# A decoder of four attentions and an expert layer: last chains and first rough scores issued in the neighbouring stage

## The chip, the cores and the metric

The kernel runs on the 8 cores of one Trainium2 chip. Each core computes two of the 16 batches by itself, and no core talks to another. The time is that of the device, in microseconds (us), of the slowest core. Each core has TensorE (PE; PEld is its weight load), VectorE (DVE), ScalarE (ACT), GpSimd (POOL) and SyncE (SP), which issues most transfers. Each engine takes its own list of instructions in order and waits on semaphores where the kernel tells it to.

## What is computed

Two decoder layers in the post-norm form, for x of 16 x 256 x 128 and a context of 16 x 1601 x 128:

```python
x = _layernorm(x + _L0_attn_ref(x, ...))            # 16 heads of 8, 256 keys      stage "rope"
x = _layernorm(x + _L0_xattn_ref(x, ctx_1024, ...)) # 16 heads of 64, 1601 keys    stage "wide"
x = _layernorm(x + _L0_ffn_ref(x, ...))             # two matmuls                  end of "wide"
x = _layernorm(x + _L1_attn_ref(x, ...))            # 16 heads of 8, 256 keys      stage "chunked"
x = _layernorm(x + _L1_xattn_ref(x, ctx_1024, ...)) # 16 heads of 8, 1601 keys     stage "cross"
x = _layernorm(x + _L1_ffn_ref(x, ...))             # 8 experts, the best one kept stage "experts"
```

Each attention is softmax(q k / sqrt(d)) v, followed (not in cross) by an output projection. All stages run in this order for both batches of a core; a stage needs the x that the one ahead of it left.

## The kernel before

The two batches of a core are called batch 0 and 1. A stage of 8-wide heads (`attention8`, called for rope, chunked and cross) has 8 groups of four heads: (0,0) to (0,3) for batch 0, (1,0) to (1,3) for batch 1. The wide stage (`wide_attention`) has 16 pairs of heads, 8 for each batch. Every stage is one `nc.Block`: at its end all engines, the issuing SP too, have to be done before the next one begins.

Scores are computed twice. First the **rough scores** of a group, queries on the rows, in chunks (unit `("A", d, n)`: chunk n of the group d places ahead): 4 chunks in rope and chunked (L916 on PE, L1115 on VectorE), 32 of 400 keys in cross (L912 and L1112), 16 in wide (L1356 and L1576). VectorE takes the maximum of each chunk; two score banks are written in turn, so PE and VectorE go in step. At the last chunk the maxima become fp16 pairs (L1123, L1125). `("MT", g)` turns them on PE (L925, L1364) and VectorE puts them into the queries (L1134, L1593), so that the exponent needs no subtraction. Only then come the **turned scores** (L935; L1377 and L1378 in wide), keys on the rows, ACT's exponentials (L1023, L1478) and the weighing with the values (L948, L1390). In wide ACT also copies the high half of a pair's keys (L1496, unit `C2`), four copies ahead of the pair's first turned scores; those of pair 0 are the first thing that ACT does in the block. POOL adds up the exponentials of wide (L1544); in the last two pairs VectorE adds those of odd steps (L1638).

The rest of a batch are units in a list that every engine walks (each does its part of a unit): X turns x, Q, K, V project it, T turns values (chunked), FG finishes a group or pair (turns the weighed sums, divides), and the tail of a batch is, in rope and chunked, EO (turn), EW (output projection L972, first part of the layer norm), a square root on POOL (`root`, L1066), EN (x written, L1163); in wide FG, EW (32 matmuls L1412), root, EN, FT, FW (the feed-forward matmuls L1427), root, FN (L1620). Queries of the 8-wide stages are spread by SP with four transfers a group (L577; once per batch in chunked) into the zeroed tensor `QZ` (`queries_apart`); the second half of it, `QZ[:, 1]`, is wide's store of weighed sums and is zeroed again by POOL at the start of chunked (L1079). Chunked's operands of Q and K go through POOL (L672, L668).

Work of a later stage goes beside an earlier one (`Beside`, `besides`): wide's keys, values and context in rope, chunked's first operands in the last pairs of wide, cross's keys (K, 16 units: ACT L471 and L472, POOL L479) and values in chunked. Before the change, rough scores of a stage's first group were issued at the start of its own block, and the whole tail of batch 1 at the end of the block in a list `post`, mixed with the next stage's X and Q units:

```python
prologue = mixed([] if prologue_made else [...], besides[0])
post = [("FG", 0)] + [u for e in ends for u in e]
if beside:
    post = mixed(post, [("beside", u) for u in beside.last])
```

The order inside a group comes from `units(b, g)`: ends of the batch ahead, own setups, FG in the middle, score chunks spread between, the neighbour's units mixed in. A BankPlan gives each unit one of three shared PSUM banks in the order of the lists. POOL's first work in the chunked block is the zeroing of `QZ[:, 1]`, then of the cross values of batch 0 (L441 and L443); VectorE's after the first maxima is cutting the cross weights (W, L485 to L490).

## Time and profile before

| | |
|---|---|
| median of 3 runs | 904.43 us (903.83 to 906.34) |
| the profiled execution, its own time | 905.66 us |
| its span on the slowest core (core 6) | 903.9 us (the cores: 895.7 to 903.9) |
| PE busy | 768.7 us, 85% |
| VectorE busy | 649.7 us, 72% |
| ACT busy | 549.0 us, 61% |
| POOL busy | 409.6 us, 45% |

The stages in that execution: rope to 145 us, wide 145 to 545, chunked 545 to 631, cross 631 to 842, experts to the end. All times in the rows are counted from the start of the span. "Busy" counts the time in which an engine works on an instruction, and matmuls are pipelined, so that a busy PE is not PE at its peak. The granted clock is given as a share of 2.4 GHz.

### The profile page before, as it was taken

What the parts mean: (1) busy time and instruction counts of PE and PEld (TensorE: products, weight loads), DVE (VectorE), ACT (ScalarE), POOL (GpSimd) and SP (SyncE); (2) the same over time, 40 slices, a digit from 0 to 9 for tenths busy, and PEclk for the clock granted to TensorE, in tenths of its full rate; (3) what the DMA queues carried; (4) which work ended last, traced back from release to release, by engine and by line L of the source; (5) the groups of instructions that cost most, each with busy time, mean ns of one, the idle gap of its engine ahead of it and who ended that gap; (6) DMA issues with size and microseconds to landing.
All of it is one profiled execution on the core that took longest, in us unless ns stands there. A gap on an engine that the chain in (4) does not pass through costs nothing. (4 is left out here: it accounts for less than half of the span.)

```text
span 903.9 us, 16134 instructions; the slowest of 8 cores (895.7 to 903.9 us)
## 1 busy us (share of the span) xinstructions
PE 768.7 (85%) x5660; PEld 348.9 (39%) x5660; DVE 649.7 (72%) x1348; ACT 549.0 (61%) x1030; POOL 409.6 (45%) x353
## 2 busy tenths in 40 slices
PE   2677875899999999999989974795899999999795
PEld 1333421344444444544434551443233333332342
DVE  2666857788887888788886657786887888882344
ACT  2244663377777788688767511392177777677594
POOL 4713430466666666576666634541212235210363
PEclk9989986899999999999999985798599999999798
DMA  6010002000000000000000001100010002100000
GB/s 175 12 40 7 27 1 71 1 1 1 1 1 1 1 1 1 1 2 1 1 2 1 15 2 35 26 1 12 1 33 28 28 9 66 48 1 1 1 1 12
DMA packets 17518, 15.14 MB, mean 17 GB/s; under 512 B 4596, under 2 KB 13558, under 8 KB 17438
## 3 DMA queue, kind: packets, MB, share of 16 engines
q1 hardware_dynamic: 14800, 11.65, 4.8%
q10 hardware_dynamic: 2638, 2.46, 1.0%
q8 instruction: 45, 0.74, 0.3%
q14 instruction: 35, 0.29, 0.1%
HBM read 12.27 MB, written 0.26 MB: 14 GB/s over the span
## 5 line engine op out<-in xcount | busy, mean ns | idle before, releaser
L1544 POOL TENSOR_TENSOR wide_acc<-wide_acc,exps 128x512 f32<-128x512 f32 (+1 forms) x164 | 208.5, 1271 | 88.8 <-ACT exps L1478 77.6
L1023 ACT ACTIVATE exps<-banks 128x512 f32<-128x512 f32 (+1 forms) x272 | 154.0, 599 | 116.0 <-PE banks L935 113.5
L1576 DVE TENSOR_REDUCE wide_mpart<-banks 128x1 f32<-128x400 f32 (+1 forms) x256 | 139.1, 572 | 55.5 <-PE banks L1356 43.3
L1478 ACT ACTIVATE exps<-banks 128x512 f32<-128x512 f32 (+1 forms) x208 | 123.4, 597 | 77.4 <-PE banks L1378 66.1
L1112 DVE TENSOR_REDUCE cross_mpart<-banks 128x1 f32<-128x400 f32 (+1 forms) x256 | 132.3, 569 | 31.7 <-PE banks L912 28.1
L1390 PE MATMUL banks<-exps,values 128*64 128x256 f32 (+1 forms) x832 | 135.9, 406 | 0.0
L1377 PE MATMUL banks<-wide_Q,keys 128*128 128x256 f16 (+1 forms) x416 | 103.5, 276 | 2.6 <-issue 1.8
L1378 PE MATMUL banks<-wide_Q,wide_whole 128*128 128x256 f16 (+1 forms) x416 | 103.1, 275 | 0.0
L1356 PE MATMUL banks<-keys,wide_Q 128*128 128x400 f16 (+1 forms) x256 | 83.7, 356 | 20.1 <-DVE wide_mpart L1576 13.7
L912 PE MATMUL banks<-keys,queries_apart 128*128 128x400 f16 (+1 forms) x256 | 84.6, 365 | 13.1 <-PEq L865 9.0
L935 PE MATMUL banks<-queries_apart,keys 128*128 128x512 f16 (+1 forms) x208 | 80.1, 391 | 5.4 <-DVEq L1136 2.8
L323 DVE TENSOR_TENSOR keys<-banks,keys 64x512 f16<-64x512 f32 (+1 forms) x128 | 73.4, 573 | 14.9 <-ACTq L300 11.7
L479 POOL TENSOR_TENSOR keys<-cross_raw,cross_hi 128x512 f16<-128x512 f32 (+1 forms) x32 | 30.2, 945 | 118.3 <-ACT cross_hi L472 117.9
L299 ACT ACTIVATE keys<-banks 64x512 f16<-64x512 f32 (+1 forms) x128 | 63.9, 499 | 30.8 <-PE banks L271 29.1
L1496 ACT ACTIVATE wide_whole<-keys 64x512 f16<-64x512 f16 (+1 forms) x128 | 68.8, 537 | 6.8 <-PEq L865 4.1
L948 PE MATMUL banks<-exps,values 128*32 128x256 f32 (+1 forms) x832 | 67.7, 397 | 0.0
L1390 PEld LDWEIGHTS banks<-exps,values 128*64 128x64 f32 (+1 forms) x832 | 41.3, 135 | 43.6 <-issue 40.2
L1356 PEld LDWEIGHTS banks<-keys,wide_Q 128*128 128x128 f16 x256 | 22.3, 98 | 84.0 <-DVE wide_mpart L1576 54.9
L280 PE MATMUL banks<-wide_wv_parts,contextT 128*128 128x512 f16 (+1 forms) x156 | 45.2, 402 | 10.0 <-DVEq L1148 3.3
L1377 PEld LDWEIGHTS banks<-wide_Q,keys 128*128 128x128 f16 (+1 forms) x416 | 41.5, 100 | 28.0 <-issue 11.2
L912 PEld LDWEIGHTS banks<-keys,queries_apart 128*128 128x128 f16 x256 | 22.9, 99 | 71.0 <-DVE cross_mpart L1112 48.4
L1378 PEld LDWEIGHTS banks<-wide_Q,wide_whole 128*128 128x128 f16 (+1 forms) x416 | 41.5, 100 | 15.8 <-issue 0.5
(231 smaller groups left out, 1170.0 us busy)
## 6 DMA issues: line engine op xcount, KB each, us to landing
moe_whole<-in_moe_w SPq DMA_DIRECT2D x16, 256.0 KB, 3.1
wide_whole<-in_ctx ACTq DMA_DIRECT2D x1, 768.0 KB
wide_whole<-in_ctx SPq DMA_DIRECT2D x1, 768.0 KB
wide_whole<-in_wide_wk ACTq DMA_DIRECT2D x1, 512.0 KB, 4.3
wide_whole<-in_wide_wv ACTq DMA_DIRECT2D x1, 512.0 KB, 6.0
queries_apart<-room SPq DMA_DIRECT2D x32, 16.0 KB, 1.8
room<-in_wide_wq SPq DMA_DIRECT2D x1, 512.0 KB, 3.5
wide_wo<-in_wide_wo SPq DMA_DIRECT2D x1, 512.0 KB, 3.7
```

What stands on the lines that cost most here:

```text
L323: nc.vector.tensor_tensor(K1[o, u[1] % 4, i, a:z], M(b, u)[r, 0:z - a], K1[r, u[1] % 4, i, a:z], ALU.subtract)
L912: last = nc.tensor.matmul(out[:, 0:z - a], QZ[:, par, 4 * g + j, t * 128:t * 128 + 128], KO[:, par, g, a:z], start=True, stop=True, skip_g ...
L935: nc.tensor.matmul(psB[0:kn[kt], i], KO[:, par, g, kt * 128:kt * 128 + kn[kt]], QZ[:, par, 4 * g + 2 * i:4 * g + 2 * i + 2, :], start=True ...
L1023: nc.scalar.activation(P[0:kn[kt], (g * STEPS + s) % 8].rearrange("p j q -> p (j q)"), psB[0:kn[kt], s % 2], ACT.Exp, scale=SCALE).then_in ...
L1112: nc.vector.tensor_reduce(mpart[:, t, j, part:part + 1], k.ps[:, score_banks[ch % AB], 0:cuts[part + 1] - cuts[part]], AX.X, ALU.max).then ...
L1356: nc.tensor.matmul(k.ps[:, SCORE_BANKS[ch % AB], 0:z - a], Q1[:, p % 4, i, t * 128:t * 128 + 128], K1[:, p % 4, i, a:z], start=True, stop= ...
L1377: nc.tensor.matmul(out, K1[:, p % 4, i, ks], Q1[:, p % 4, i, :], start=True, stop=False, skip_group_check=True)
L1378: last = nc.tensor.matmul(out, K2[:, p % 2, i, ks], Q2[:, p % 4, i, :], start=False, stop=True, skip_group_check=True)
L1390: last = nc.tensor.matmul(psO[i * DQ:(i + 1) * DQ, 0:S], V[0:kn[t], t, (2 * p + i) * DQ:(2 * p + i + 1) * DQ], P[0:kn[t], (p * KT + t) % 8 ...
L1478: nc.scalar.activation(P[0:kn[t], (p * KT + t) % 8].rearrange("k i q -> k (i q)"), psB[0:kn[t], (p * KT + t) % 2], ACT.Exp, scale=SCALE).t ...
L1544: nc.gpsimd.tensor_tensor(out[0:kn[t]], out[0:kn[t]], exps_of(p, t)[0:kn[t]], ALU.add).then_inc(p_summed, 1)
L1576: nc.vector.tensor_reduce(mpart[:, t, 1 - i, part:part + 1], k.ps[:, SCORE_BANKS[ch % AB], 0:cuts[part + 1] - cuts[part]], AX.X, ALU.max). ...
```

## The change

Two things are moved, for rope, wide and chunked.

1. **The tail of batch 1** leaves the block's end and becomes units of the following stage. Rope's (FG, EO, EW, R for the root, EN) is spread over the rough scores of pair 1 in wide's first pair. Wide's (eight units) is spread over groups (0,0), (0,1) and (0,2) of chunked; the zeroing of `QZ[:, 1]` becomes a POOL unit `ZQ` behind wide's EW. Chunked's stands in group (0,0) of cross. Cross keeps its tail at its block's end.
2. **The rough scores and maxima of a stage's first group** and their MT become units (`A0`, `MT`) of the stage ahead: wide's 16 in group (1,3) of rope, chunked's 4 in the last pair of wide, cross's 32 in group (1,3) of chunked.

So that this is possible, the next stage's X and first Q go to the end of group (1,2), with the others in (1,3); EW and EN of batch 0 move a group ahead ((1,1) and (1,2)); chunked's X and Q of batch 1 come at the end of (0,2), its K, V and T in (0,3), its rough scores are planned anew; all its first-batch operands are made inside wide; cross's X and Q of batch 1 go from (0,0) to (0,1). New waits: X on a semaphore `x_done` of the stage ahead, the first A0 on the last maxima of that stage, the first weighing on its copy of the weighed sums, cross's first key part on wide's last sums. Tensors local to a stage are now cut from one buffer (`Arena`), and biases are read with a broadcast. The bodies of the units are as they were. The core of the diff:

```diff
+    groups = ([1, 2], [3], [4], [5], [6], [7], [], []) if rope else ([1, 2], [3], [], [4], [5, 6], [7], [], [])
...
-    ends = [[], [("EL",)], [], [("EN",)]] if cross else [[], [("EO",)], [("EW",)], [("EN",)]]
+    ends = [[], [("EL",)], [], [("EN",)]] if cross else [[], [("EO",)], [("EN",)], []]
+    ROOT_AT = 3 if cross else 2
...
+        if not cross and not first and g == 1:
+            u += [("EW",)]
...
+        elif first and g == 3 and chunked:
+            return mixed(u + chunks + turn, side(b, g))
...
-                for ch in range(CA):
-                    scores(0, 0, 0, ch, -1)
-                max_rows(-1, 0, ("MT", 3))
...
+    def pe_unit(pe, b, u):
+        if u[0] == "A0":
+            scores(pe, 0, 0, 0, u[1], -1)
+        elif u[0] == "MT":
+            max_rows(pe, -1, 0, u)
+        elif u[0] in ("FG", "EO", "EW"):
+            end_pe(pe, b, b * NG - 1, u)
...
+        elif u[0] == "ZQ":
+            before.read_out(pool)
+            nc.gpsimd.memset(QZ[:, 1], 0.0).then_inc(k.apart_set, 1)
...
-        return [("A", 1, c) for c in range(CA)] + u if first and p == 0 else u
+        return spread(opening, [("A", 1, c) for c in range(CA)]) + u if first and p == 0 else u
...
+            if (b, g) == (1, 2):
+                u = u + by("wide", -1, [("X",)])
+            if (b, g) == (1, 3):
+                u = by("wide", -1, [("Q", 0)]) + mixed(u + by("wide", -1, [("Q", 1), ("Q", 2)]), by("wide", -1, wide.first[:-1])) + by("wide", -1, wide.first[-1:])
...
+        def beside_wide(p):
+            if p < 7:
+                return {5: later[:2], 6: later[2:4]}.get(p, [])
+            return later[4:] + by("chunked", -1, chunked.first)
...
+        chunked_made.setups = [[], [], [], [("K", 0), ("K", 1), ("V", 0), ("V", 1), ("T", 0), ("T", 1)]]
+        tail = by("wide", NB, wide.tail)
+
+        def beside_chunked(b, g):
+            u = besides[b * NG + g]
+            if b == 0 and g < 3:
+                ends = (tail[:2] + by("chunked", -1, [("ZQ",)]), tail[2:6], tail[6:] + by("chunked", 0, [("X",), ("Q", 0), ("Q", 1)]))[g]
+                u = ends[:1] + mixed(ends[1:], u)
+            if (b, g) == (1, 2):
+                u = u + by("cross", -1, [("X",), ("Q", 0)])
+            if (b, g) == (1, 3):
+                u = mixed(u + by("cross", -1, [("Q", 1), ("Q", 2), ("Q", 3)]), by("cross", -1, cross.first[:-1])) + by("cross", -1, cross.first[-1:])
+            return u
...
+        attention8(k, cross, {"chunked": chunked}, [], lambda b, g: tail if (b, g) == (0, 0) else [],
+                   by("cross", NB, cross.tail), cross_sync, before_pool=lambda pool: context.set_values(pool, 1), also=weights)
```

Written out, TensorE's list of chunked's group (0,0) is now: wide's FG, chunks 0 and 1 of the next group, cross's W, chunks 2 and 3, wide's EW, MT, one cross key unit, two chunks, ZQ, two chunks. That of group (1,3) begins with cross's chunks 0 to 2, with nothing ahead of them but the group's own first turned scores.

## Rows read from the trace of the kernel before

**Rows 1.** Busy time by stretch: stretch and length, then each engine, granted clock, DMA.
```profile
core 6: us, PE busy (x) PEld busy (x) DVE busy (x) ACT busy (x) POOL busy (x), PEclk, DMA share, GB/s
144.60:157.00 12.40, 8.27 (x18) 1.73 (x18) 9.90 (x24) 4.29 (x8) 0.00 (x0) 0.50 0.43 130
157.00:184.70 27.70, 23.38 (x131) 10.35 (x131) 19.25 (x39) 12.81 (x23) 13.80 (x11) 0.86 0.00 1
506.00:524.10 18.10, 18.10 (x252) 9.42 (x256) 14.71 (x13) 8.15 (x14) 14.65 (x9) 1.00 0.09 18
524.10:544.80 20.70, 12.21 (x186) 10.34 (x185) 8.79 (x22) 1.86 (x4) 5.15 (x6) 0.80 0.01 1
544.80:555.90 11.10, 2.61 (x10) 0.83 (x10) 9.46 (x10) 0.00 (x0) 9.50 (x3) 0.50 0.26 71
555.90:597.60 41.70, 34.61 (x550) 19.11 (x551) 31.98 (x65) 20.48 (x40) 17.04 (x12) 0.78 0.07 14
597.60:617.70 20.10, 18.86 (x183) 9.33 (x182) 17.28 (x54) 17.70 (x36) 8.26 (x9) 1.00 0.01 2
617.70:631.60 13.90, 4.21 (x22) 2.37 (x18) 7.09 (x22) 1.11 (x3) 0.83 (x2) 0.78 0.07 19
631.60:650.40 18.80, 15.67 (x35) 3.57 (x36) 17.21 (x39) 0.00 (x0) 5.96 (x2) 0.50 0.00 1
650.40:680.40 30.00, 28.51 (x192) 9.79 (x192) 23.92 (x50) 20.23 (x37) 3.86 (x5) 0.91 0.10 25
```

**Rows 2.** Timeline, rope to wide: start, length, engine, line, operation, count, idle before.
```profile
127.01 0.60 ACT L1023 ACTIVATE exps<-banks 128x512 f32<-128x512 f32 x1 [0.16 <-issue]
...
134.88 0.44 PE L360 MATMUL banks<-identity,x 128*128 128x128 f32 x2
...
145.02 4.41 ACT L1496 ACTIVATE wide_whole<-keys 64x512 f16<-64x512 f16 x8 [4.09 <-PEq L865]
...
145.72 9.36 DVE L1576 TENSOR_REDUCE wide_mpart<-banks 128x1 f32<-128x400 f32 x16 [0.38 <-PE banks L1356]
...
157.02 0.39 PE L1377 MATMUL banks<-wide_Q,keys 128*128 128x256 f16 x1 [0.71 <-DVEq L1594]
```

**Rows 3.** Timeline, last pair of wide to the start of chunked.
```profile
513.92 1.25 DVE L1602 TENSOR_TENSOR queries_apart<-wide_oT,wide_rsum 128x256 f32<-128x256 f32 x1
...
529.23 5.46 PE L1412 MATMUL banks<-wide_wo,queries_apart 128*128 128x128 f32 x32 [2.47 <-DVEq L1603]
534.62 1.10 PE L611 MATMUL banks<-room 128*32 128x64 f32 x64
...
543.77 0.60 DVE L1620 TENSOR_SCALAR x<-wide_y,wide_mv,wide_rstd 128x128 f32<-128x128 f32 x2 [0.81 <-POOL wide_rstd L1549]
544.75 3.52 POOL L1079 MEMSET queries_apart<- 128x4096 f16 x1 [1.01 <-POOLq L1335]
...
548.20 5.65 POOL L441 MEMSET values<- 128x6656 f32 x1
548.35 5.54 DVE L1123 TENSOR_SCALAR minus_max<-chunked_mfull 128x8 f16<-128x8 f32 x1
```

**Rows 4.** Timeline inside chunked: transpose of batch 1, exponentials, POOL, batch 1's start.
```profile
561.97 0.64 PE L598 MATMUL banks<-identity,x 128*128 128x128 f32 x2
...
571.27 2.43 POOL L672 TENSOR_TENSOR room<-room 128x512 f16<-128x512 f32 x1 [4.33 <-DVEq L722]
...
572.09 0.60 ACT L1023 ACTIVATE exps<-banks 128x512 f32<-128x512 f32 x1 [3.23 <-PE banks L935]
...
586.80 0.60 ACT L1023 ACTIVATE exps<-banks 128x512 f32<-128x512 f32 x1 [1.08 <-PE banks L935]
...
597.08 0.38 PE L935 MATMUL banks<-queries_apart,room 128*128 128x512 f16 x1
```

**Rows 5.** Timeline, chunked to cross.
```profile
620.76 10.06 SPq L577 DMA_DIRECT2D queries_apart<-cross_QC  x16
...
632.19 15.49 DVE L1112 TENSOR_REDUCE cross_mpart<-banks 128x1 f32<-128x400 f32 x32 [4.98 <-PE banks L912]
...
650.27 0.61 PE L935 MATMUL banks<-queries_apart,keys 128*128 128x512 f16 x1 [1.31 <-DVEq L1136]
```

More of the change, by code:

```diff
@@ L814, in attention8 @@
[L814 to L819 removed]
+        if not cross and not first and g == 1:
+            u += [("EW",)]
+        chunks, turn = chunks_at(b * NG + g), [] if last and g == 3 else [("MT", g)]
@@ new lines, in decoder, with wide_sync @@
+        attention8(k, rope, {"wide": wide}, mixed(own, others[:early]) + by("rope", -1, rope.first), beside_rope, [],
+                   rope_sync, before_act=load_context, before_pool=rope_pool)
+        c_rope_made.close()
+        wide.allocate()
+        chunked = attention8_phase(k, c_chunked, "chunked", chunked_w, chunked_made, wide)
+        def wide_sync(sp):
+            wide.load(sp)
+            chunked_made.load(sp)
+            for g in range(chunked_made.groups):
+                chunked_made.spread(sp, 0, g)
@@ L2007, in decoder @@
+        c_chunked.close()
         experts(k, out, weights)
```

1654 lines of the change are left out of this document (889 added, 765 removed).

## The prediction

> **What bounds the kernel now.** I read the busy shares by stretch first, then the timeline across each change of stage. Inside the stages VectorE or TensorE is busy over 80% of the time. At three of the four changes of stage one engine works through a list alone while the others stand: rope to wide, wide to chunked, chunked to cross. In [rows 1] the reader is to compare columns: in 144.6 to 157.0 us ACT and POOL do almost nothing that belongs to scores, VectorE is busy 9.90 of 12.4 us, TensorE's granted clock is 0.50 (its lower level, 1.2 GHz). The same in 631.6 to 650.4 (VectorE 17.21 of 18.8, ACT 0.00, clock 0.50). From 524.1 to 555.9 nothing is above half busy except VectorE behind a memset. The fourth change (cross to experts) is not touched by the diff: its tail still closes the cross stage.
>
> **The change, part by part.** No instruction that computes goes away or is added, and the block boundaries stay. The bias read with a broadcast has the same elements, and the local tensors only lie elsewhere: nothing for both. The new semaphore waits cost what they wait for, and I count them where they fall. So every gain is from what stands beside what, and I cost it as three dates: when the wide stage, the chunked stage and the cross stage can do their first turned scores (the first matmul of the exponentials).
>
> *Rope to wide.* Before, the wide x-transpose is at 134.88, and the first turned scores at 157.02 [rows 2]; between them lie the projections, rope's tail up to 144.6, the block change (0.4 us) and 16 score chunks, 9.36 us on VectorE. After, the tail of batch 0 is one group earlier, the x-transpose ends group (1,2) and the 16 chunks stand in group (1,3), which begins near 127 (its first exponential is at 127.01 [rows 2]). TensorE's first foreign chunk waits for Q0: transpose 0.4, copy 0.4, matmul 0.7, copies 0.8, VectorE 1.4, so about 130. From there VectorE holds the pace: 9.36 (chunks), 1.39 + 0.46 (keys), 0.8 (sums of a group), 2.6 (Q1, Q2), 0.55 (maxima to fp16), 0.4 and 0.6 (turn, copy): 16.2, with 2 of gaps 148.5. Then the wait that nobody had before: the four copies of the high key parts, 4.41 us on ACT [rows 2], are still the first thing of the wide block. They lay beside the 9.36 us of chunks; now TensorE's first turned scores wait for them alone. 148.5 + 0.5 + 4.4 + 0.5 = 154, a gain of 3 us. Rope's tail (1.8 + 0.6 + 0.8 = 3.2 us of VectorE) now lies in the first pair of wide, where VectorE is busy 19.25 of 27.7 and in lockstep with TensorE over two banks [rows 1], so I charge it whole. **Rope to wide: 0**, bounds -5 (tail falls into the gaps, and 2 us more) to +5 (nothing gained, tail and a wait of 2).
>
> *End of wide.* The last pair takes in two value projections (1.10 each on TensorE), two turns (0.63), four score units (4 x 0.4) and the maxima turn (0.4), which is 5.5 us in a stretch where TensorE is busy 18.10 of 18.1 [rows 1, 3]; one key projection leaves it for the pair ahead, which is just as full. The last weighing ended at 524.1; the block now ends at 529.6 plus 1 of waits, so chunked starts at 530.5. POOL gets one 2.4 us subtraction earlier, beside its sums, which had gaps.
>
> *Chunked, first half.* At 530.5 POOL starts with the memset of the cross values as before, 5.65 us [rows 3]. The wide tail is a chain: sums turned, reciprocal 1.76, multiply, 32 matmuls 5.46, two layer norms with POOL's root in each. Alone it took from 525.7 to 544.37 (the matmuls at 529.23, the last norm at 543.77 and 0.60 long [rows 3]). Now it is spread over three groups, and has two new waits. First, in front: turned scores, exponential and copy of the weighed sums, 1.6 us, and the multiply. Then its first root stands in POOL's order behind one key part (1.16) and behind the 3.52 us memset of the other half of the queries, which itself waits for the 32 matmuls. Dates after the block's start: matmuls 6.3 to 11.7; y and maxima to 14; key part to 15.7; memset to 19.2; root 20; from the first norm to the second took 6.4 us (537.96 to 544.37), with 2.1 for the foreign work between, 28.5; x-transpose of chunked's batch 1 at 29, so 559.5. Before it was at 561.97 [rows 4]: almost nothing is gained on this date itself. What is gained is beside it: the first three groups of batch 0 (before, 555.9 to 592) and 6 of the 16 cross key units run in those 29 us; ACT needs for them 12 x 0.6 + 6 x 1.3, 15 us.
>
> How VectorE and a memset share is one term of it. The row: a 128x8 tensor_scalar, elsewhere 0.18 us, took 5.54 us and ended with the memset that had begun just ahead of it [rows 3]; a multiply of two SBUF inputs took 1.25 us instead of 0.42 beside a POOL addition. I let the multiply wait for the memset's end, 1.3 us. The Trainium skill, page "SBUF — State Buffer", section "Who interferes with whom", says that an instruction with two SBUF inputs contends only with a GpSimd instruction that reads SBUF, not with one that only writes; by that rule the multiply does not wait and the date is 28 instead of 29, the sum 1.3 us lower. No row here has such a pair, so I keep the dearer value and let the range hold both.
>
> *Chunked, from that transpose to batch 1.* Before, 561.97 to 597.08 [rows 4], 35 us, since groups, keys and maxima of four groups were still to do. After, only the operands and one group: projections and VectorE to Q1 6 us, POOL's 1.16 and 2 x 2.4 to 9.5 (2.43 for one, the first of four alike [rows 4]), two more subtractions behind a key part of 1.16 to 14.8 (the spread of the queries, 2.54 of issue and the landing, is inside that), four maxima 2.8, one key unit and the fp16 step 0.6, turn and add 1.8: 20.5, so batch 1 starts at **580** (before 597.1). VectorE has some 17 us of work in it.
>
> *Batch 1 and the cross start.* Groups (1,0) to (1,2) are set by ACT, 17.70 of 20.1 us busy [rows 1], 5.5 a group, with 8 for the first that now holds two groups' maxima. The cross transpose and Q0 close (1,2): Q0 is ready near 598.5. Then the chunks' first wait: SP's four issues and the landing, 2.5 + 1.8 us [rows 5], with all of group (1,3) behind it on TensorE, so 603. On VectorE: 32 chunks at 0.484 (15.49), values 1.8, group 0.8, Q1 to Q3 3.2: 22 with small gaps, 625; maxima, turn, add 2.7; block 0.5: **628**. Before, first turned scores are at 650.3 [rows 5]; there 16 issues of SP (10.06 us) had held the block change from 627.2 to 631.5 and then the 32 chunks ran alone. SP's last four issues now end before VectorE. Gain 22 us. Chunked's tail (0.5 + 1.8 + 0.6, with the copy 2.9 us of VectorE, a first wait of 1.3 for the copy out, nearly nothing from the later Q0) goes into the cross group, 23.92 of 30.0 busy: +4.5.
>
> **Sum**: 0 - 22 + 4.5 = -17.5. On the profiled execution, 905.66 us: 888.2. The median of the three is 904.43, 1.2 below it: **887**. A control from above: VectorE's busy time over 524.1 to 650.4 is 8.79 + 9.46 + 31.98 + 17.28 + 7.09 + 17.21 = 91.8 [rows 1]; less 5.4 of standing, 6.2 moved into wide and 2.9 moved into cross it is 77.3 in the 97.5 us that I give it, 79%, as busy as the stages are elsewhere.
>
> **Rivals.**
> (a) The chain's waits are covered and VectorE alone sets the stretch: 530.5 + 77.3 + one spread of 4.3 + 1 = 613, 15 us better, **872**. For it: VectorE's lists are dense. Against it: operands of batch 1 hang on the whole tail. 0.17.
> (b) The new neighbours tread on each other: TensorE takes its list in order, so each foreign unit that waits holds the stage's own scores. In the cross stage a chunk costs 0.6 to 0.75 (40 chunks in 30 us [rows 1]) and not 0.484 where others stand between; at 0.15 more for 32 chunks and the same in the other two lists, 8 us: **895**. 0.18.
> (c) No change, **904**: the transpose of batch 1 comes at 46 instead of 29 after the block's start, so all that is gained goes back into waiting for the wide tail, with the stage's work as a filler. 0.06.
> (d) Slower, **912**: the same place, one mechanism. Each of the tail's eight steps gets one slot in the lists of three groups, and POOL's memset, two roots and the key parts stand in one queue. Before, the first two of these groups took 16 and 15 us (the chunked loop began at 555.9 [rows 1], their successors' exponentials are at 572.09 and 586.80 [rows 4]); if the tail's steps are met only at that pace, the tail's last step, in the third group, is met after 31 us and more, and each of its eight waits adds its own; at 2.9 apiece (one POOL subtraction or memset each) the transpose is at 54. It decides from 46.5 on. Against it: those groups were long for their own operands, which have been moved behind. 0.07.
>
> **How the numbers follow.** Forecast 0.52. Range: 870 (rival a, with the multiply not held) to 899 (rival b with the +5 of the rope change less a little); c and d, 0.13, lie outside. Within 0.3%, 2.7 us, nothing can be told from no change. Faster 0.87, same 0.06, slower 0.07.
>
> **What would show it.** First turned scores of wide at 154 with TensorE waiting for ACT's high copies; the chunked block at 530.5; a root of POOL right behind a 3.5 us memset; chunked's batch 1 at 580; first turned scores of cross at 628; no stretch with ACT at 0.00 ahead of it; the SP queue not the last at that block change; from there to the end as before plus 4.5. I am wrong if the cross start has moved by less than 15, if the first pair of wide or the first group of cross is longer by over 6, or if the wide stage itself has moved.

## The result and the profile after

The changed kernel takes **924.32 us** (median of four runs) against 904.13 us before: a ratio of 1.0224, 95% interval 1.0202 to 1.0246. It is 20 us slower where 17 us less were forecast, and outside the range. The profiled execution has a span of 922.4 us on its slowest core (core 0). In some executions the cores of one die show a lower granted clock and the time is some per cent longer; ratios and lengths are taken from the others. The busy time of the engines changed little and in both directions (TensorE 772.9 us, 4.2 more, VectorE 642.9, 6.8 less, ScalarE 551.0, GpSimd 408.8), so the 20 us are mostly idle time.

To find the place I took from each profile the start of the first exponential of every group and pair. The distance to the next one is the group's length, the median of the eight cores is used. All lengths below are such medians or their sums, in us. Most of them repeat within 0.1 from kernel to kernel; those inside chunked don't all: (1,0) is 8.2 to 10.4 and (1,2) 8.6 to 10.5 in runs that leave both groups as the change has them. The steps of the prediction are put into the same stretches; they sum to its -17.5.

| Stretch | before | after | forecast | measured |
|---|---|---|---|---|
| rope (1,3) and the first wide pair | 57.7 | 64.3 | 0 | +6.6 |
| wide, pairs 5, 6, 7 of batch 1 | 53.0 | 68.1 | +5.5 | +15.1 |
| last exponential of wide to batch 1 of chunked | 74.8 | 63.7 | -22.8 | -11.1 |
| chunked (1,0) to (1,2) | 15.4 | 24.8 | +3.6 | +9.4 |
| chunked (1,3), to the first exponential of cross | 37.3 | 34.0 | -8.3 | -3.3 |
| first group of cross | 28.4 | 31.3 | +4.5 | +2.9 |
| sum | | | -17.5 | +19.6 |

Pairs 1 to 4 of batch 1 and all of batch 0 behind the first pair of wide are the same within 0.1, and so is cross behind its first group, up to the start of its last one. What was forecast as a gain did come (the two stretches with a minus), at half its size, and every other stretch is longer.

The busy time of the changed kernel by stretch, which answers to [rows 1] (same columns):

```profile
core 0: us, PE busy (x) PEld busy (x) DVE busy (x) ACT busy (x) POOL busy (x), PEclk, DMA share, GB/s
126.80:158.90 32.10, 15.89 (x75) 5.78 (x75) 17.61 (x47) 13.23 (x28) 0.00 (x0) 0.75 0.13 25
158.90:191.10 32.20, 25.37 (x142) 11.69 (x144) 23.44 (x53) 13.47 (x26) 15.86 (x13) 0.88 0.07 24
...
495.10:517.80 22.70, 19.03 (x240) 9.17 (x242) 12.67 (x18) 12.10 (x22) 10.60 (x8) 0.92 0.01 1
517.80:545.90 28.10, 22.97 (x326) 12.28 (x326) 18.74 (x23) 9.12 (x16) 15.43 (x10) 0.93 0.06 11
545.90:585.20 39.30, 30.28 (x286) 17.54 (x287) 22.67 (x60) 15.37 (x29) 17.27 (x12) 0.74 0.08 20
585.20:606.10 20.90, 14.22 (x306) 8.89 (x305) 12.53 (x23) 7.19 (x14) 12.17 (x7) 0.77 0.12 27
606.10:632.20 26.10, 20.55 (x139) 9.27 (x137) 17.03 (x48) 16.13 (x31) 7.02 (x8) 0.83 0.01 2
632.20:666.00 33.80, 21.15 (x97) 8.12 (x97) 24.23 (x55) 2.82 (x6) 0.71 (x1) 0.65 0.03 8
666.00:697.30 31.30, 28.08 (x186) 9.79 (x186) 25.12 (x59) 19.77 (x36) 9.49 (x6) 0.91 0.00 1
```

The reader is to see how loose the stretch from 545.9 to 606.1 is: VectorE is busy 35.2 of 60.2 us (58%, the prediction's control had 79% up to cross), TensorE 44.5 at a granted clock of 0.74 and 0.77. Before, the idle time stood in a few places between stages. Now it is cut up and lies inside the groups. The last pair of wide, full before (18.10 of 18.1 us [rows 1]), now has 5.1 us, up to the next block, in which TensorE stands.

The timeline of the changed kernel, core 0 (start, length, engine, line, operation, count, idle before it and who ended it), answers to [rows 2 to 5]:

```profile
153.30 4.41 ACT L1706 ACTIVATE local<-keys 64x512 f16<-64x512 f16 x8 [6.05 <-PEq L1117]
157.86 0.37 PE L1636 MATMUL banks<-local,keys 128*128 128x256 f16 x1 [4.89 <-ACT local L1706]
159.83 0.69 PE L942 MATMUL banks<-identity,local 128*128 128x128 f32 x2 [0.96 <-ACT local L930]
160.96 0.57 DVE L1389 TENSOR_REDUCE local<-banks 128x1 f32<-128x400 f32 x1 [8.38 <-PE banks L1367]
...
496.35 2.34 POOL L718 TENSOR_TENSOR room<-room 128x512 f16<-128x512 f32 x1 [2.05 <-DVEq L768]
499.04 1.26 POOL L1750 TENSOR_TENSOR local<-local,exps 65x512 f32<-65x512 f32 x1 [0.35 <-issue]
500.35 0.65 PE L1428 MATMUL banks<-local 128*64 128x256 f32 x4 [3.58 <-POOL local L1750]
501.88 0.60 ACT L1695 ACTIVATE exps<-banks 128x512 f32<-128x512 f32 x1 [4.68 <-PE banks L1637]
...
546.05 5.65 POOL L482 MEMSET values<- 128x6656 f32 x1 [2.26 <-POOLq L1619]
549.46 1.76 DVE L1461 RECIPROCAL local<-banks 128x256 f32<-128x256 f32 x1 [3.79 <-ACT local L1414]
551.30 0.42 DVE L1463 TENSOR_TENSOR queries_apart<-local 128x256 f32<-128x256 f32 x1
553.01 1.20 PE L878 MATMUL banks<-room,queries_apart 128*128 128x256 f16 x4 [3.04 <-DVE local L902]
554.01 6.18 PE L1437 MATMUL banks<-local,queries_apart 128*128 128x128 f32 x32
560.45 0.60 ACT L1193 ACTIVATE exps<-banks 128x512 f32<-128x512 f32 x1 [9.83 <-PE banks L1131]
562.64 1.15 POOL L522 TENSOR_TENSOR keys<-local 128x512 f16<-128x512 f32 x1 [10.38 <-ACT local L513]
563.73 3.51 POOL L1028 MEMSET queries_apart<- 128x4096 f16 x1
567.20 0.70 POOL L1488 TENSOR_TENSOR local<-local,minus_half 128x2 f32<-128x2 f32 x1
579.10 0.41 PE L644 MATMUL banks<-identity,x 128*128 128x128 f32 x2 [2.26 <-DVEq L1483]
605.45 0.61 PE L1131 MATMUL banks<-queries_apart,room 128*128 128x512 f16 x1 [1.31 <-DVEq L923]
...
628.09 0.66 PE L644 MATMUL banks<-identity,x 128*128 128x128 f32 x2 [2.65 <-DVEq L987]
636.40 0.85 PE L874 MATMUL banks<-keys,queries_apart 128*128 128x400 f16 x2 [4.21 <-DMA queries_apart<-local]
665.33 0.59 PE L1131 MATMUL banks<-queries_apart,keys 128*128 128x512 f16 x1 [0.63 <-PEq L1117]
```

Read from the top. TensorE waits for the copies of the high keys (153.30), then for the turning of rope's last weighed sums, and VectorE gets its first maxima of pair 1 only after 8.38 us. At the end of pair 5 a subtraction that POOL does for chunked (496.35) stands ahead of the pair's last sum (499.04). The next pair's turning of the sums, near the head of TensorE's list, holds everything there until 500.35. In chunked's first group ACT idles for 9.83 us: TensorE first waits 3.04 us for a maximum that stands behind the tail's reciprocal and multiply on VectorE (553.01), then the 32 matmuls hold the group's own turned scores for 6.18. After that come POOL's first cross key, the memset and the root. The chain reaches x of batch 1 at 579.10 and batch 1 at 605.45. At 628.09 TensorE waits for x of cross, at 636.40 for the spread queries.

### The profile page after: what moved, and what is told of

It is laid out like the page before. It is cut to its first block and busy times, and to the rows that moved or that the text cites. A ratio compares the mean times of both kernels' runs of the same rounds, so it can differ in the third digit from the quotient of the medians.

```text
span 922.4 us, 16136 instructions; the slowest of 8 cores (915.7 to 922.4 us)
## 1 busy us (share of the span) xinstructions
PE 772.9 (84%) x5660; PEld 351.3 (38%) x5660; DVE 642.9 (70%) x1348; ACT 551.0 (60%) x1030; POOL 408.8 (44%) x353
## 5 line engine op out<-in xcount | busy, mean ns | idle before, releaser
L1750 POOL TENSOR_TENSOR local<-local,exps 128x512 f32<-128x512 f32 (+1 forms) x164 | 208.0, 1268 | 96.5 <-ACT exps L1695 85.6
L1389 DVE TENSOR_REDUCE local<-banks 128x1 f32<-128x400 f32 (+1 forms) x256 | 139.2, 571 | 65.9 <-PE banks L1367 53.5
L899 DVE TENSOR_REDUCE local<-banks 128x1 f32<-128x400 f32 (+1 forms) x256 | 133.1, 568 | 28.9 <-PE banks L874 24.4
L1636 PE MATMUL banks<-local,keys 128*128 128x256 f16 (+1 forms) x416 | 104.2, 277 | 6.8 <-ACT local L1706 4.9
L1637 PE MATMUL banks<-local 128*128 128x256 f16 (+1 forms) x416 | 104.1, 277 | 0.0
L1367 PE MATMUL banks<-keys,local 128*128 128x400 f16 (+1 forms) x256 | 82.3, 347 | 22.1 <-DVE local L1389 17.6
L1706 ACT ACTIVATE local<-keys 64x512 f16<-64x512 f16 (+1 forms) x128 | 68.8, 537 | 8.8 <-PEq L1117 6.0
L522 POOL TENSOR_TENSOR keys<-local 128x512 f16<-128x512 f32 (+1 forms) x32 | 30.1, 944 | 96.4 <-ACT local L513 95.8
L1146 PE MATMUL banks<-exps,values 128*32 128x256 f32 (+1 forms) x832 | 67.7, 398 | 0.0
L902 DVE TENSOR_REDUCE local<-banks 128x2 f32<-128x512 f32 x64 | 42.9, 690 | 27.4 <-PE banks L878 24.4
L1747 POOL TENSOR_TENSOR local<-exps 128x512 f32<-128x512 f32 x16 | 20.5, 1279 | 79.3 <-ACT exps L1695 79.3
L320 PE MATMUL banks<-local,contextT 128*128 128x512 f16 (+1 forms) x156 | 45.8, 405 | 9.7 <-DVEq L970 6.3
L1636 PEld LDWEIGHTS banks<-local,keys 128*128 128x128 f16 (+1 forms) x416 | 41.6, 100 | 30.7 <-issue 13.8
```

The costliest lines, as they stand in the source:

```text
L899: nc.vector.tensor_reduce(mpart[:, t, j, part:part + 1], bank[:, 0:cuts[part + 1] - cuts[part]], AX.X, ALU.max).then_inc(s_free, 1)
L1367: nc.tensor.matmul(k.ps[:, SCORE_BANKS[ch % AB], 0:z - a], Q1[:, p % 4, i, t * 128:t * 128 + 128], K1[:, p % 4, i, a:z], start=True, stop= ...
L1389: nc.vector.tensor_reduce(mpart[:, t, 1 - i, part:part + 1], k.ps[:, SCORE_BANKS[ch % AB], 0:cuts[part + 1] - cuts[part]], AX.X, ALU.max). ...
L1636: nc.tensor.matmul(out, K1[:, p % 4, i, ks], Q1[:, p % 4, i, :], start=True, stop=False, skip_group_check=True)
L1637: last = nc.tensor.matmul(out, K2[:, p % 2, i, ks], Q2[:, p % 4, i, :], start=False, stop=True, skip_group_check=True)
L1750: nc.gpsimd.tensor_tensor(out[0:kn[t]], out[0:kn[t]], exps_of(p, t)[0:kn[t]], ALU.add).then_inc(p_summed, 1)
```

## Experiments

Theory A, from these rows: each engine takes its list in order, so a moved unit that waits holds all the work behind it, in its own stage too, and this costs more than the idle time that the move fills.

### The three borders taken back, all together and one by one

A tail or first rough scores that are taken back stand between the stages as before; a wide block with a `closing` and a `prologue` list does that. The core of the edit for rope to wide (run r_back):

```diff
-            if (b, g) == (1, 2):
-                u = u + by("wide", -1, [("X",)])
-            if (b, g) == (1, 3):
-                u = by("wide", -1, [("Q", 0)]) + mixed(...)
...
-        attention8(k, rope, ..., beside_rope, [], ...)
+        attention8(k, rope, ..., beside_rope, mixed(by("rope", NB, rope.tail), by("wide", -1, [("X",), ("Q", 0), ("Q", 1), ("Q", 2)])), ...)
...
-        wide_attention(k, wide, ..., by("rope", NB, rope.tail), wide_sync)
+        wide_attention(k, wide, ..., [], wide_sync, prologue=by("wide", -1, wide.first))
```

w_back does the same for wide to chunked (with chunked's operands in pairs 5 to 7 and its plan of rough scores as before), c_back for chunked to cross, u_all all three.

> All moves of the change taken back, at all three borders of stages (the tail of batch 1 and the first rough scores stand between the stages again), while the tensors still lie in the one shared buffer, the biases are still read with a broadcast and the new semaphores stay. Theory A (the moved units wait in lists that are taken in order, and what stands behind them waits too): 904, within 3 us of the kernel before. Rival B (the slower time comes from what goes along with the moves: the placement of the tensors, the broadcast read, the added waits): stays at 915 to 924.

> Only the border rope to wide taken back: the tail of rope's batch 1 and wide's X and Q between the stages, wide's 16 first rough scores and maxima at the start of its block. Theory A: the first exponential of wide was 3 to 5 us late against the shift of rope and the first pair was 32.2 us long instead of 27 (rows of both profiles), so this gives back 6 to 7 us: 917 to 918. Theory C (a price that lies in one border, the one from wide to chunked, and the two others gained as forecast or cost nothing): 924, no change.

> Only the border wide to chunked taken back: wide's tail with the last values of chunked at the end of its block, chunked's four first rough scores at the start of its block, its operands of batch 1 made in its first three groups and its rough scores planned as before. Theory A by the stretches of both profiles: +15 us in wide's last three pairs, -28 between the last exponential of wide and the first of chunked, +15.5 in group (0,3) and +4.7 in group (1,0), so 7 us: 917. Theory C: all 20 us come back, 904.

> Only the border chunked to cross taken back: chunked's tail mixed with cross's X and Q between the stages, cross's 32 first rough scores and maxima at the start of its block. Theory A by the stretches: group (1,2) +5.5 us for the wait for x, group (1,3) with what follows to the first exponential of cross -3.6, first group of cross +2.5: 5 us come back, 919. The prediction's own step says that the move gained 17.5 us here: then this kernel is slower than the changed one, at about 940.

| Run | ratio to before | interval |
|---|---|---|
| changed kernel | 1.0224 | 1.0202 to 1.0246 |
| r_back | 1.0120 | 1.0097 to 1.0144 |
| w_back | 1.0154 | 1.0136 to 1.0172 |
| c_back | 1.0213 | 1.0193 to 1.0232 |
| u_all | 1.0054 | 1.0026 to 1.0082 |

Rope to wide costs 1.04% (9.4 us), wide to chunked 0.70% (6.3), chunked to cross 0.11%, which the intervals can't tell from nothing. By the lengths at each border it is 6.9, 6.6 and 0 us. The three ratios sum to 1.85%, and all three borders together give 1.70%: they are nearly independent. The rival "one border carries all" falls. The expectation of c_back puts the forecast's whole 17.5 us at chunked to cross, and that misreads the forecast. By its own steps it had 3.1 us of gain there (+0.7 in (1,2), -8.3, +4.5), and 14.4 at wide to chunked (+5.5, -22.8, and +2.9 in (1,0) and (1,1)). So the run that should have been slower than the changed kernel by 14 us is w_back, and it is 6 us faster; c_back should have been 3 us slower and is level. But u_all is 5 us above the kernel before, not 0 to 3. By lengths, 3.9 of them lie in chunked's (1,3), 41.2 against 37.3.

### Two score banks instead of three

The row of u_all (core 6) beside the 15.49 us of [rows 5]:

```profile
629.89 18.83 DVE L899 TENSOR_REDUCE local<-banks 128x1 f32<-128x400 f32 x32 [5.02 <-PE banks L874]
```

The same 32 maxima follow each other every 588 ns and not every 484 (one by itself takes 560 to 576 ns in either kernel; with three banks they overlap). The diff holds the reason, and I had missed it: before, cross's rough scores went in turn to **three** banks from the first chunk on (the text ahead of the prediction, which says two for all, is wrong on this); the change gives the first 32 only two, since chunked still uses the third.

```diff
-        bank = SCORE_BANKS[n % 2] if n < CA else score_banks[(n - CA) % len(score_banks)]
+        bank = score_banks[n % len(score_banks)]
```

Run u3 is u_all with this edit. Run c3 is the changed kernel with it; there the units of group (1,3) keep to the other two shared banks, and the first matmul into the third waits until that is free.

> As u_all (all three borders taken back), and cross's 32 first rough scores written in turn to three score banks, as the kernel before does, and not to two. In u_all the 32 maxima took 18.83 us in a row (588 ns each), in the kernel before 15.49 us (484 ns each). Theory D (the change also took the third bank from these scores, and with two VectorE waits for each bank's matmul): 15.5 us again, 3.3 us less, 904 to 905. Rival (the maxima are slower for another reason, such as where their output lies): 908, no change against u_all.

> The changed kernel with one edit: cross's 32 first rough scores, in chunked's group (1,3), go in turn to three banks; the units of that group use the two others. Theory D: group (1,3) with its 26 us from first to last chunk is paced by VectorE, whose chunk costs 104 ns less, 3.3 us less, 921. Rival (in this group the foreign units between the chunks pace it and not the banks, and these have one bank less): no change or 1 to 2 us slower, 924 to 926.

u3: ratio 0.9981 (0.9950 to 1.0011), no difference from the kernel before. Its row (core 0):

```profile
631.77 15.49 DVE L901 TENSOR_REDUCE local<-banks 128x1 f32<-128x400 f32 x32 [5.01 <-PE banks L876]
```

So the shared buffer, the biases read with a broadcast and the new semaphores cost nothing that can be measured, as forecast, and the 5 us were mostly the missing bank. In c3 group (1,3) falls from 34.0 to 31.5 and its ratio is 1.0149 (1.0104 to 1.0193). Theory D holds in both places; this interval is wide, so the 2.5 us by length are the better figure.

### Rope to wide

hi_early moves ACT's four copies; they become units of rope's group (1,3):

```diff
+                u = mixed(u, by("wide", -1, [("C2", 0, i) for i in range(4)]))
...
-            for c in range(4):
-                copy_high(0, 0, c)
```

rf_back takes only the first rough scores back (with x and three queries), rt_back only the tail (`closing` of rope).

> The changed kernel with one edit: ACT makes the four copies of pair 0's high keys (4.41 us) as units inside rope's group (1,3) and not first thing in the wide block. Theory A (TensorE's first turned scores of wide wait for these copies, 4.89 us in the profile, with nothing beside them): 4 to 4.5 us less, 920, all of it between the last rope group and the first exponential of wide. Rival (they only move the wait, since x, Q0 and the maxima of (1,3) or the copies' own place behind ACT's exponentials take it over): under 1 us, 923 to 924.

> The changed kernel with wide's 16 first rough scores and maxima taken out of rope's group (1,3) and put at the start of the wide block again (x and the first three queries of wide between the stages), while rope's tail stays in wide's first pair. If the tail in the first pair is what costs (theory A1: VectorE has 3.1 us more and its first maxima stand behind the turning of rope's last sums): rope's last group to the first exponential of wide falls by 5 us or more against the kernel before (31 to 26), the first pair stays at 32, together 58, 6 us less than the changed kernel, 918. If the ACT copies with nothing beside them are what costs (theory A2), the first pair falls too, to 28 or 29, and the time to 914.

> The changed kernel with rope's tail of batch 1 taken out of wide's first pair and put alone behind rope's last group, while wide's first rough scores stay in that group. The first pair falls from 32.2 to the 26.5 of the kernel before by theory A1; the stretch ahead of it grows by a tail with nothing beside it, a chain of two turns, a projection, two copies, the norm and a root, 7 to 9 us: together 2 us slower than the changed kernel, 926. By theory A2 the first pair keeps 2 to 3 of its 5.7 us and the time is 928.

hi_early: rope's (1,3) falls from 32.1 to 29.3, and the first pair of wide grows from 32.2 to 34.2, together 0.8 less: nearly all of the wait for the copies comes back as another. The ratio (1.0150, interval 1.0093 to 1.0207) is too wide to say more. In its profile (core 7) the first turned scores no longer wait for the copies, and the maxima still come late:

```profile
152.63 0.60 ACT L1714 ACTIVATE exps<-banks 128x512 f32<-128x512 f32 x1 [7.37 <-PE banks L1652]
...
154.69 0.58 DVE L1389 TENSOR_REDUCE local<-banks 128x1 f32<-128x400 f32 x1 [3.99 <-PE banks L1367]
```

With u3 for "neither", the lengths of (1,3) and the first pair together make a table of the two moves:

| | tail between the stages | tail in wide's first pair |
|---|---|---|
| first rough scores at the start of wide | 57.4 (u3) | 60.7 (rf_back, ratio 1.0174) |
| first rough scores in rope's (1,3) | 67.7 (rt_back, ratio 1.0249) | 64.3 (changed) |

Each move alone loses. In rf_back the first pair is 33.0 (u3 26.5), 6.5 more, for 2.8 us of VectorE's work in the tail: theory A1, the tail inside the pair is what costs there, though its 58 for the sum were 2.7 too few. In rt_back the first pair is 27.7 and (1,3) 40.0, much as expected. The 16 chunks, 9.36 us of VectorE in a row [rows 2], save nothing when they stand in (1,3): the stretch up to the first exponential of wide is 27.7 with the chunks alone behind the group (rf_back) and 32.1 with them inside it (changed; 29.3 in hi_early, where the copies don't follow them), all without the tail.

### Wide to chunked

w_front puts chunked's operands at the front of wide's pairs 6 and 7, so that POOL's subtractions no longer stand ahead of a pair's last sum. To do so it also moves the first query projection from pair 5 to 6 and the first key projection from 6 to 7, which is how the kernel before shares them out (there at the end of each pair's list):

```diff
-            u += side(p)
+            n = 2 if p > 5 else 0
+            u = side(p)[:n] + u + side(p)[n:]
...
-                return {5: later[:2], 6: later[2:4]}.get(p, [])
-            return later[4:] + by("chunked", -1, chunked.first)
+                return {5: later[:1], 6: later[1:3]}.get(p, [])
+            return later[3:] + by("chunked", -1, chunked.first)
```

> The changed kernel with one edit: in wide's last three pairs chunked's x stays last in pair 5, its two query projections come first in pair 6 and its two key projections first in pair 7, ahead of the pair's own units, the rest as in the change. Theory A (POOL's 2.4 us subtraction for chunked stands ahead of the last sum of a pair, and the next pair's turning of the sums, met at step 1 of 13 since the list is long, holds TensorE 3.6 and 1.7 us and ACT 4.7 and 4.0 us): pairs 5, 6, 7 of batch 1 fall from 21.4, 22.7, 24.1 us to about 20, 19, 21, so 8 us less, 916. Rival E (the three pairs are longer for their own added matmuls and maxima on TensorE and VectorE, not for waits): under 2 us less, 922 to 924.

Pairs 5, 6, 7: 19.9, 19.7, 24.0 (changed: 21.4, 22.7, 24.1; before: 19.9, 17.7, 15.5). The ratio is 1.0113 (1.0065 to 1.0161). So 4.5 us of the 15.1 came from where the operands stand. The 1.5 in pair 5 are the query projection that has left it: the pair is as long as before. The 3.0 in pair 6 fit theory A, for the wait of 3.58 us behind the late sum (500.35) lies in this pair; but the run moves and reorders at once and doesn't part the two. For pair 7 theory A was wrong. That one is longer mostly for what stands in it: in w_front a projection of chunked (64 matmuls, 1.10 us) in a step makes it 2.15 us instead of 1.12; there are four of these, two more than before, and seven smaller units follow. By TensorE's time that is the 5.5 us of the forecast, and to this extent rival E holds. The other 3 us of the 8.5 have no run of their own; the row of w_front (core 7) shows 2.05 of them, in which TensorE waits for VectorE ahead of the first turn of chunked's values:

```profile
528.03 0.63 PE L663 MATMUL banks<-identity,room 128*128 128x128 f32 x4 [2.05 <-DVEq L757]
```

zq_late moves the memset of the queries behind the second root, tail_first puts the tail's units ahead of cross's, root_near is tail_first with both roots one group earlier in POOL's order:

```diff
-                ends = (tail[:2] + by("chunked", -1, [("ZQ",)]), tail[2:6], tail[6:] + by("chunked", 0, [("X",), ...]))[g]
-                u = ends[:1] + mixed(ends[1:], u)
+                ends = (tail[:2] + by("chunked", -1, [("ZQ",)]) + tail[2:3], tail[3:7], tail[7:] + by("chunked", 0, [("X",), ...]))[g]
+                u = ends + u
```

> The changed kernel with one unit moved: the zeroing of the other half of the queries (3.5 us on POOL) stands behind the second root of wide's tail and not ahead of the first. Step of the prediction (the root stands behind the memset on the chain to chunked's x of batch 1): x comes 3 us earlier; the memset then lies between it and POOL's subtractions, beside the projections. Theory A: 2 us less, 922. Rival (the chain is paced by TensorE's and VectorE's lists, the memset is covered): 924, x at the same distance from the block's start.

> The changed kernel with one edit: in chunked's first three groups the units of wide's tail stand ahead of cross's units and not mixed with them, so that the 32 matmuls come two units earlier, the turning and the feed-forward one or two, and x, Q0, Q1 ahead of two cross keys; the memset is still ahead of the first root. Theory F (each step of the tail is met only at its place in the list, at the pace of the group's own chunks and exponentials): x of batch 1 comes 3 to 5 us earlier after the first exponential of chunked (now 30.6), the first half of chunked is as much shorter, 920. Theory G (POOL's memset and roots and the tail's own durations set the date): x within 1 us of 30.6, 924.

> As tail_first with one edit: the two roots of wide's tail stand one group earlier in POOL's order (right behind the memset and right behind the feed-forward unit), ahead of cross's keys, on which they don't depend. Theory H (POOL takes its list in order, and the root waits 7 us for a cross key that comes through three other engines): the first root comes at 15 us after the block's start and not at 22.7, x of batch 1 at 27 to 29 after the first exponential of chunked (tail_first 34.5, changed kernel 30.6), 6 us less than tail_first: 921 to 922. Rival (the next step, the norm's last part on VectorE and TensorE's turning, is met at its place in the next group's list and not before): x at 33 to 34.5, 927 to 928.

| Run | ratio (interval) | x of batch 1 after the first exponential of chunked | from there to batch 1 |
|---|---|---|---|
| changed | 1.0224 | 30.6 | 26.3 |
| zq_late | 1.0308 (1.0263 to 1.0353) | 37.5 | 26.9 |
| tail_first | 1.0293 (1.0273 to 1.0313) | 34.5 | 25.9 |
| root_near | 1.0251 (1.0223 to 1.0279) | 32.0 | 25.6 |

Theory A, F and H expected all three to be faster than the changed kernel, and none is. zq_late and tail_first are slower; the interval of root_near overlaps that of the changed kernel, but from the first exponential of chunked to that of batch 1 it takes 58.7 us, where the changed kernel takes 56.8 and tail_first 60.4. zq_late is no clean test: without the memset in its list the 32 matmuls came a few places later too, and group (0,0) alone grew by 3.7 us; (0,2), where the memset went, by 3.2. It suggests that a few places in a list are worth more than the memset. tail_first got the matmuls 5.6 us after the block's start (7.9 in the changed kernel, 551.12 and 554.01), and lost it again. On POOL (core 0) the memset was done at 560.38, and the root stood behind a cross key, which came through TensorE, ACT and VectorE's cutting of the weights, now all later:

```profile
567.01 1.16 POOL L522 TENSOR_TENSOR keys<-local 128x512 f16<-128x512 f32 x1 [6.63 <-ACT local L513]
568.12 0.71 POOL L1488 TENSOR_TENSOR local<-local,minus_half 128x2 f32<-128x2 f32 x1
```

root_near has the root 7.9 us earlier after the block's start (14.8 and not 22.7), as theory H said. But VectorE takes up the result at its own place, 8.2 us later, as the rival said, and x comes 2.5 us earlier and not 6:

```profile
560.92 0.71 POOL L1488 TENSOR_TENSOR local<-local,minus_half 128x2 f32<-128x2 f32 x1
...
569.85 0.59 DVE L1481 TENSOR_SCALAR x<-local 128x128 f32<-128x128 f32 x2
...
580.52 0.41 PE L644 MATMUL banks<-identity,x 128*128 128x128 f32 x2 [2.06 <-DVEq L1483]
```

So the date of x hangs on the places of the tail's units in four lists at once; one list mended, another holds it.

### Chunked to cross

c_order is c3 with cross's x and first query at the start of the last group, then the values and the other queries, and the 32 chunks last:

```diff
-                u = u + by("cross", -1, [("X",), ("Q", 0)])
...
-                u = mixed(u + by("cross", -1, [("Q", 1), ("Q", 2), ("Q", 3)]), by("cross", -1, cross.first[:-1])) + by("cross", -1, cross.first[-1:])
+                u = by("cross", -1, [("X",), ("Q", 0)]) + u + by("cross", -1, [("Q", 1), ("Q", 2), ("Q", 3)] + cross.first)
```

> The changed kernel with three banks for cross's first rough scores (as the run c3) and another order in chunked's last groups: cross's x and Q0 leave group (1,2) for the start of (1,3), then come the values and the other queries and only then the 32 chunks, so that the 2.5 us of issues and the landing of the first queries lie beside that work. Theory A (TensorE waits for x in (1,2), 2.7 us, and for the spread queries in (1,3), 4.2 us, with everything else behind it): (1,2) falls from 9.3 to 5.5, (1,3) stays at 31 to 32, 4 us less than the run c3, 917. Rival (the chain norm, x, Q0, spread, chunks is as long wherever its units stand, and VectorE's work behind it is the same): within 1 us of c3, 921.

Ratio 1.0127 (1.0088 to 1.0166), 916.04 us. Group (1,2) falls from 9.3 to 5.6 and (1,3) from 31.5 to 30.6, 4.2 us less than c3 from (1,2) to the end of cross's first group. TensorE (core 0) now waits 0.53 us for x, and SP's issues begin 4.6 us ahead of the first chunks, beside values and queries:

```profile
622.18 0.41 PE L644 MATMUL banks<-identity,x 128*128 128x128 f32 x2 [0.53 <-DVEq L989]
625.60 11.57 SPq L621 DMA_DIRECT2D queries_apart<-local  x16
630.21 0.50 PE L876 MATMUL banks<-keys,queries_apart 128*128 128x400 f16 x2
```

From (1,2) to the end of cross's first group this is 67.5 us; before it was 70.5, in the changed kernel 75.0. At this border the moves do gain, once the waits stand behind the own work and not ahead of it.

### What is left when the losing moves are taken back

best1 has two borders as before and the third as in c_order. best2 keeps wide to chunked changed, with w_front and tail_first; best3 is best2 with root_near.

> The borders rope to wide and wide to chunked as in the kernel before, the border chunked to cross as in the run c_order (three banks, x and Q0 at the start of the last group, chunks last, chunked's tail in the first group of cross). If the account by borders is whole: u3 stood at 0.998 of the kernel before, and c_order's border (group (1,2) to the first group of cross) is 4.0 us shorter than u3's (67.5 against 71.5), so 900 to 901, 0.3 to 0.5% faster than the kernel before. If the gain of that border hangs on what the others leave behind, no difference from the kernel before, 904.

> As best1, but the border wide to chunked stays changed, with the operands at the front of wide's last pairs (w_front) and the tail's units ahead of cross's (tail_first). w_front's stretch from pair 5 to group (1,1) was 140.8 us, u3's 140.6. By theory F the tail's order takes 3 to 5 more off: 897, 0.8% faster than the kernel before. By theory G it is level with best1, 901.

> As best2 with the same edit as root_near. Theory H: 6 us less than best2, 901 to 902, level with best1 (900). Rival: 907, as best2.

best1: 900.06 us, ratio 0.9975 (0.9962 to 0.9987), the only version here that is faster than the kernel before. The gain is 0.25%, small but clear of its interval. u3 and c_order had foretold it by their lengths, so it doesn't hang on the other borders. best2 is 1.0066 (1.0047 to 1.0085) and best3 1.0042 (1.0026 to 1.0058): best3 is 2 us ahead of best2 by the ratios, whose intervals overlap, and 0.7 by the lengths of the border, not 6, and both stay behind best1. In best3 the border wide to chunked, from pair 5 to group (1,1), takes 145.5 us against 139.0 in best1, where it is as before. Neither is the best order that was tried: w_front alone had this border at 140.9 (the changed kernel 146.9), and best2 and best3 spoil that with tail_first's order, which by itself had made it longer by 4 (151.0). w_front's border together with c_order's was not run; from these lengths I estimate it at 2 us behind best1, 902. So none of the orders tried makes the border pay; that none can is not shown.

## Why the prediction was wrong, step by step

- **What bounds the kernel.** "Nothing is above half busy" from 524.1 to 555.9 is a misreading: TensorE is busy 12.21 of 20.7 us [rows 1], 59%, in the first two thirds of it. No term of the sum hangs on this.
- **No instruction costs more; borders of blocks, tensors, biases, waits: nothing.** Right but for one thing that it overlooked: the first 32 chunks of cross lost a bank, 2.5 us in the changed kernel (c3), 3.3 in a row (u3). "15.49" for the chunks in (1,3) was the figure of three banks.
- **"Rope to wide: 0", bounds -5 to +5.** +6.6. The copies do hold TensorE as forecast (4.89 us), but a tail charged with its own 3.2 us costs 6.5 in the pair (rf_back). And the first turned scores came at 157.86 and not 154: the chunks in (1,3) stand among units of three lists, and the last maxima were at 150.15 where I had 148.5 less the gaps. The step that failed is the date of the turned scores and the price of the tail. Copies exposed and tail in the pair were rightly foreseen, but the gain of 3 us to pay for the tail was not there, and the copies are worth 0.8 us only (hi_early), since other waits stand behind them.
- **End of wide, +5.5 and 1 of waits.** +15.1. The step that failed is the price of units by TensorE's time alone. 4.5 us came back in w_front, most of them the sum behind POOL's subtraction; "POOL gets one 2.4 us subtraction earlier, beside its sums, which had gaps" had no one waiting for the sum that stands behind it. The rest is pair 7, 8.5 us where 5.5 were forecast, and 2.0 in pair 6.
- **Chunked, first half: x 29 us after the block's start, root behind the memset.** 33 us; root at 21.2 (567.20 less 546.05; forecast 20), so this step was off by little until there. From the root to x it took 11.9 us where the forecast had 9.
- **"20.5" from x to batch 1.** 26.3. Four projections, maxima and subtractions on three engines, in lists that hold the group's own work and cross's keys as well; and the first projection (at 581.78) took 1.67 us, at a granted clock of 0.66 from 581 to 584, where it takes 1.10 before [rows 3]; TensorE had stood for 2.26 us ahead of x.
- **8, 5.5 and 5.5 for (1,0) to (1,2).** 9.6, 5.4, 9.7. The third is the wait for x ahead of the group's own work, 4 us (c_order gives it back). It was in no sum.
- **(1,3): 29 us with the first wait of 4.3.** 34.0. The wait is there (4.21), the bank 2.5 more, and the order 1 (c_order 30.6). The 1.6 us that are left to 29 stay open.
- **Tail in cross's first group, +4.5.** +2.9: put too dear, as only the next term is besides.
- **The multiply held by the memset, 1.3 us.** In the changed kernel it took 0.42 us (551.30), but the memset beside it ended at 551.70, so this row can't tell. The addition of y and x, with two SBUF inputs as well, can: in best2 (core 7) it keeps its 0.42 us and ends 2.5 us ahead of the memset's end, while the instruction with one input behind it is held.

```profile
545.55 3.51 POOL L1030 MEMSET queries_apart<- 128x4096 f16 x1 [5.79 <-PE banks L1440]
546.14 0.42 DVE L1473 TENSOR_TENSOR local<-local,x 128x256 f32<-128x256 f32 x1
547.53 1.55 DVE L172 TENSOR_SCALAR local<-local 128x2 f32<-128x2 f32 x1
```

So the term of 1.3 us was put too dear. The Trainium skill, page "SBUF — State Buffer", section "Who interferes with whom", says that an instruction with two SBUF inputs contends only with a GpSimd instruction that reads SBUF; with that rule, which I weighed and did not take, these rows agree.
- **Rivals.** (b) is what happened: foreign units that wait hold the stage's own scores. I priced it at 8 us in the rough scores of three lists. The six stretches together came out 37 us above the forecast, most of it outside those lists. (d) had the right queue and the wrong size: it wanted x at 54 after the block's start, and it came at 33; that its 912 lies nearest to the result is luck. (a) is refuted, and with it the control behind it: 77 us of VectorE's work say nothing of the length of a stretch in which four engines hand each other single units.

The step that weighs most is the date of chunked's batch 1. The forecast had it 17 us earlier than before; from pair 5 of wide to that date the changed kernel needs 4 us more than the kernel before (+15.1 and -11.1). The common fault: I took the moved units as work that fills idle time, and wrote down for each what hides it. I did not write down, list by list, who stands behind it while it waits.

## To carry to other kernels

Work moved into a neighbouring stage costs its waits as well as its busy time, wherever engines take fixed lists: for each moved unit find the operand that comes last and what stands behind it on each engine, and put the unit behind the own work of its group, not ahead (c_order gained 4 us over c3 by nothing else). A chain of small steps across four engines can cost more inside a busy stage than its busy time (rope's tail 6.5 us for 2.8 of VectorE, chunked's no more than its own). Rough scores paid only at chunked to cross in c_order, where what they wait for had been started ahead of them, and a buffer that they lose on the way (here a bank) is part of the price.

## What the runs showed of the hardware

- 128x400 maxima that VectorE takes from PSUM in a row follow each other every 484 ns with three banks (u3) and every 588 ns with two (u_all), though one by itself takes 560 to 576 ns in both. The third bank hides 104 ns of the hand-over with TensorE for each.
- A memset of POOL (3.51 us) held a VectorE instruction on 128x2 values with one SBUF input for 1.55 us, until it ended (0.17 us elsewhere; best2 and tail_first), while an addition with two SBUF inputs beside the same memset kept its 0.42 us.
- TensorE's granted clock fell where the idle time was cut up: in groups (1,0) to (1,2), where before it was 1.00 [rows 1], it was 0.83, with waits of up to 2.65 us between the units. From (1,3) to the first exponential of cross it was 0.65, and before it had been 0.78 and 0.50 in the two stretches of [rows 1] at that place, so there it did not fall.
